# Set-up of a fused attention and FP8 block: weights laid out by the host, latents in two halves, side work inside the first head group

## What was changed

The host lays the weights out as they are used: the no-rope parts of `w_q_b` and `w_kv_b` and the FFN weight turned, the rope and value columns apart, the small vectors in one tensor, the modulation weight in three. The transposes of these weights on TensorE are gone. Layer norm, latents and rms norm run in two halves of 512 tokens; the sums of squares come from ScalarE, straight from PSUM. For group 0's first half, the turned rope columns come from a second projection ("r") with turned weights, and VectorE, not GpSimd, forms the low parts of q. The first scores are issued at step -2 of one list of steps; the second half of the values, the absorbed weights of groups 2 to 4, gate and second modulation are side pieces of group 0. Values are read where they are, without the copy per group. The mask product of the diagonal units is gone: GpSimd writes zeros over the future keys after the exponential, on [128, 4, 128], before the value product.

```diff
+def plan():
+
+    steps = {s: [] for s in range(START, NALL + Y_STEP + T_STEP + 1)}
+
+    def put(at, kind, g, i):
+        steps[at].append((kind, g, i))
+
+    for i in range(HG):
+        put(START + i, "q", 0, i)
+        put(START + i, "r", 0, i)
+    for qt in range(3):
+        for i in maxima_of(qt):
+            put(-4 + qt, "m", 0, i)
+        put(-4 + qt, "q", 0, HG + qt)
+    put(-1, "q", 0, HG + 3)
+    wide_first = (3, 3, 3, 4, 4, 4, 5, 5,  6, 6, 7, 7, 8, 8, 9, 9,
+                  10, 11, 11, 12, 13, 13, 14, 15,  16, 17, 17, 18, 19, 20, 21, 22)
+    wide_then = (0, 0, 1, 1, 2, 2, 3, 3,  4, 5, 5, 6, 6, 7, 8, 8,
+                 9, 10, 10, 11, 11, 12, 13, 13,  14, 15, 16, 17, 18, 19, 20, 21)
+    q_first, q_then = (10, 13, 16, 18, 22, 25, 28, 30), (3, 5, 7, 9, 16, 19, 28, 30)
+    m_first = (22, 23, 24, 25, 26, 27, 27, 28, 29, 30, 31, 32, 33, 34, 34, 35)
+    for i, at in zip(maxima_of(3), (0, 0, 1, 1)):
+        put(at, "m", 0, i)
+    for g in range(NG):
+        for i, at in zip(range(N_EARLY, len(ROWMAX)), wide_then if g else wide_first):
+            put(g * NU + at, "m", g, i)
+        if g < NG - 1:
+            for i, at in enumerate(q_then if g else q_first):
+                put(g * NU + at, "q", g + 1, i)
+            for i in range(N_EARLY):
+                put(g * NU + (16 + i if g else m_first[i]), "m", g + 1, i)
+    for at, what in ((0, ("a", 2)), (1, ("v", 4)), (2, ("v", 5)), (2, ("v", 6)), (3, ("v", 7)), (4, ("a", 3)), (5, ("a", 4)),
+                     (6, ("gate", 0)), (7, ("mod2", 0))) + tuple((8 + i, ("v", NT + i)) for i in range(NT)):
+        put(at, what[0], 0, what[1])
+    last = (NG - 1) * NU
+    put(last + 4, "b", NG - 1, 0)
     for t in range(NT):
-        at = LAST[t] + Y_STEP
-        steps[at].append(("y", t))
-        steps[at + T_STEP].append(("t", t))
+        at = last + LAST[t] + Y_STEP
+        put(at, "y", NG - 1, t)
+        put(at + T_STEP, "t", NG - 1, t)
     return steps
...
+            def drop_future(n):
+
+                g, u = divmod(n, NU)
+                qt = LAST.index(u)
+                pool.wait_ge(*front[0])
+                pool.wait_ge(exp_done, NS + n + 1)
+                four = probs[:, u % NP_, :].rearrange("p (j n) -> p j n", j=HG)
+                nc.gpsimd.affine_select(four, four, [[0, HG], [1, P]], ALU.is_ge, 0.0, base=0,
+                                        channel_multiplier=-1).then_inc(mask_done, 1)
+                in_turn(mask_done, g * NT + qt + 1)
...
+            for s, pieces in STEPS.items():
+                if 0 <= s + LAG < NALL and (s + LAG) % NU in LAST:
+                    drop_future(s + LAG)
...
+            for c in range(NCH):
+                wait_job(f"x{c}1")
+                act.wait_ge(dve_read, 1)
+                act.wait_ge(c_sil, 1)
+                nc.scalar.activation(hT[:, 1, c * CH:(c + 1) * CH], ps[:, BANK[f"x{c}1"], :], ACT.Identity,
+                                     bias=modc[:, 1:2], scale=modp[:, 3:4]).then_inc(act_read, 1)
...
+            for t in range(NT):
+                b = BANK[f"lat{t // 2}"]
+                wait_job(f"lat{t // 2}")
+                for part, (n0, n, square) in enumerate(((0, QL, qn[:, t, :]), (QL, KVL, kcat[:, t, 0:KVL]))):
+                    src = ps[:, b, (t % 2) * 256 + n0:(t % 2) * 256 + n0 + n]
+                    last = nc.scalar.activation(square, src, ACT.Square, scale=float(n) ** -0.5,
+                                                accum_out=sums[:, t // 4, part, t % 4:t % 4 + 1])
+                last.then_inc(sums_ready, 1)
...
+            def latent_heads(c):
+                part = slice(c * CH, (c + 1) * CH)
+                wait_job(f"qT{c}")
+                nc.scalar.activation(qc_hi[:, part], ps[0:QL, BANK[f"qT{c}"], :], ACT.Copy,
+                                     scale=cols[0:QL, 2:3]).then_inc(qc_hi_ready, 1)
+                wait_job(f"kT{c}")
+                b = ps[:, BANK[f"kT{c}"], :]
+                nc.scalar.activation(kT[:, part], b[0:KVL, :], ACT.Copy, scale=cols[0:KVL, 3:4])
+                nc.scalar.activation(k_hi[:, part], b, ACT.Copy, scale=cols[:, 3:4]).then_inc(k_hi_ready, 1)
...
-            pe.wait_ge(in_wqb, 16)
-            for part, (n0, n1) in enumerate(((0, NOPE // 2), (NOPE // 2, NOPE))):
-                for i in range(4):
-                    b = open_job(FIRST_JOB["wqT"] + 4 * part + i)
-                    for hh in range(5):
-                        last = nc.tensor.transpose(b[0:n1 - n0, hh * QL:(hh + 1) * QL], wqb[:, 5 * i + hh, n0:n1],
-                                                   ident[0:QL, 0:QL])
...
-            pe.wait_ge(in_wkvb, 16)
-            for part, (n0, n1) in enumerate(((0, NOPE // 2), (NOPE // 2, NOPE))):
-                for i in range(3):
-                    b = open_job(FIRST_JOB["wkT"] + 3 * part + i)
-                    for hh in range(min(8, NH - 8 * i)):
-                        last = nc.tensor.transpose(b[0:n1 - n0, hh * KVL:(hh + 1) * KVL], wkvb[:, 8 * i + hh, n0:n1],
-                                                   ident[0:KVL, 0:KVL])
...
+            def scores(n):
+                g, u = divmod(n, NU)
+                qt, kt = UNITS[u]
+                b = score_bank(u)
+                if n < NS:
+                    wait_read(pe, ("v3", "v1")[n])
+                else:
+                    pe.wait_ge(exp_done, n + 1)
                 if n == 0:
-                    pe.wait_ge(lo_ready, NCH)
-                if PRE[n] == ("m", 0):
-                    pe.wait_ge(hi_ready, 2 * NCH)
-                piece(0, 0, *PRE[n], n, n, PRE[n - NM] if n >= NM else None, 0)
-            pe.wait_ge(consts, 6)
-            pe.wait_ge(masks, 2)
-            pe.wait_ge(lo_ready, 2 * NCH)
-            pe.wait_ge(act_read, late_read(len(LATE) - 1))
-
-            def scores(g, par, u):
-                qt, kt = UNITS[u]
-                n = g * NU + u
-                b = score_bank(u)
-                pe.wait_ge(exp_done, n + 1)
+                    pe.wait_ge(k_lo_ready, 1)
+                    pe.wait_ge(consts, 6)
                 if u == 0 or (kt == 0 and qt * P == CH):
                     pe.wait_ge(q_lo_done, NTR + g * NPJ + HG * (qt * P // CH + 1))
+                    pe.wait_ge(k_lo_ready, qt * P // CH + 1)
                 if kt == 0:
                     pe.wait_ge(shift_done, g * NT + qt + 1)
-                keys, cols = slice(kt * P, (kt + 1) * P), slice(qt * P, (qt + 1) * P)
-                nc.tensor.matmul(b, k_hi[:, keys], q_hi[par][:, :, cols], start=True, stop=False)
-                nc.tensor.matmul(b, k_hi[:, keys], q_lo[par][:, :, cols], start=False, stop=False)
-                nc.tensor.matmul(b, k_lo[:, keys], q_hi[par][:, :, cols], start=False, stop=False)
-                last = nc.tensor.matmul(b, ones_r[:, :], shift[:, qt, :, :], start=False, stop=(kt < qt))
-                if kt == qt:
-                    last = nc.tensor.matmul(b, ident_bf[:, :], mask_kq[:, :].unsqueeze(1).broadcast_to([P, HG, P]),
-                                            start=False, stop=True)
-                last.then_inc(score_ready, 1)
-
-            def value_product(g, par, u):
+                keys, part = slice(kt * P, (kt + 1) * P), slice(qt * P, (qt + 1) * P)
+                hi, lo = q_hi[g % 2], q_lo[g % 2]
+                nc.tensor.matmul(b, k_hi[:, keys], hi[:, :, part], start=True, stop=False)
+                nc.tensor.matmul(b, k_hi[:, keys], lo[:, :, part], start=False, stop=False)
+                nc.tensor.matmul(b, k_lo[:, keys], hi[:, :, part], start=False, stop=False)
+                nc.tensor.matmul(b, ones_r[:, :], shift[:, qt, :, :], start=False, stop=True).then_inc(score_ready, 1)
...
+                if kt == qt:
+                    pe.wait_ge(mask_done, g * NT + qt + 1)
...
+            def project_turned(b, i):
+
+                if i == 0:
+                    pe.wait_ge(rot_lo, 1)
+                wh, wl = (w[:, i * ROPE:(i + 2) * ROPE] for w in (wrot_hi, wrot_lo))
+                nc.tensor.matmul(b, wh, qc_hi[:, 0:CH], start=True, stop=False)
+                nc.tensor.matmul(b, wh, qc_lo[:, 0:CH], start=False, stop=False)
+                return nc.tensor.matmul(b, wl, qc_hi[:, 0:CH], start=False, stop=True)
...
+            def rope_turned(b, i):
+
+                if i == 0:
+                    dve.wait_ge(in_sin, 16)
                 dve.wait_ge(q_sum, i + 1)
-                V.tensor_tensor(q, b[:, :], tab_cos[:, cols], ALU.mult)
-                V.tensor_tensor(half[KVL:mid, :], b[mid:DK, :], tab_sin[KVL:mid, cols], ALU.mult)
-                V.tensor_tensor(half[mid:DK, :], b[KVL:mid, :], tab_sin[mid:DK, cols], ALU.mult).then_inc(sin_done, 1)
+                V.tensor_tensor(swapped[KVL:DK, i % NSW, :], b[KVL:DK, :], tab_sin[KVL:DK, 0:CH],
+                                ALU.mult).then_inc(sin_done, 1)
...
+            def first_remainder(i):
+
+                dve.wait_ge(q_hi_done, i + 1)
```

(149 more changed lines are left out.)

885 lines of the change are left out of this document (413 added, 472 removed).

## The program it belongs to

```python
mod = (_silu(c) @ wmod).reshape(1, 6, 1, -1)
sa, ca, ga, sb, cb, gb = (mod[:, i] for i in range(6))
ga, gb = (sign(g) * maximum(abs(g), 0.25) for g in (ga, gb))
h = _layernorm(x) * (1 + ca) + sa
# attention: S 1024, 20 heads, NOPE 192, ROPE 64, V_DIM 32, KV_LORA 64, Q_LORA 96
q = (_rmsnorm(h @ w_q_a, g_q_a) @ w_q_b)            # 20 heads x (192 + 64)
ckv = h @ w_kv_a                                    # 64 latent + 64 rope
kv = _rmsnorm(ckv[..., :64], g_kv_a) @ w_kv_b       # 20 heads x (192 + 32)
# rope on the 64 rope columns of q and on k_rope, which all heads share
scores = einsum('bhqd,bhkd->bhqk', q, k) * 256 ** -0.5
attn = softmax(where(causal, scores, finfo.min))
x = x + ga * (einsum('bhqk,bhkd->bhqd', attn, v) @ w_o)
h = _layernorm(x) * (1 + cb) + sb
x = x + gb * (fp8(h) @ fp8(weight).T + bias)
```

## Where the time went without the edit

| What | Before |
|---|---|
| Time, median of 3 (range) | 457.25 us (456.9 to 459.9) |
| Profiled execution, its time / its span | 457.34 us / 455.4 us |
| Busy PE / VectorE / ScalarE / GpSimd | 405.5 / 351.2 / 251.0 / 190.6 us |
| Mean granted TensorE clock | 0.956 |

### One profiled run, no edit

One profiled execution on the slowest core, in us unless ns is written; L12 is line 12 of the kernel. 1 busy time (PEld: TensorE's weight loads), 2 busy tenths in 40 slices (PEclk: granted clock), 3 DMA queues, 4 the chain that ended last, 5 costly groups with the idle time before them and its releaser, 6 DMA issues.

```text
span 455.4 us, 9562 instructions
## 1 busy us (share of the span) xinstructions
PE 405.5 (89%) x3618; PEld 306.0 (67%) x3618; DVE 351.2 (77%) x803; ACT 251.0 (55%) x520; POOL 190.6 (42%) x151
## 2 busy tenths in 40 slices
PE   0694898999999999999999999999999999999813
PEld 0694567677777777777776777777777777777501
DVE  3517745688998688998688997788998678986667
ACT  0163466757677666676567586567587333343150
POOL 0202255968562537553447454348354211111202
PEclk9997979899999999999999999999999999999955
DMA  8990000000000000000000000000000200000002
GB/s 234 213 307 2 1 2 0 1 2 2 0 2 2 1 1 1 2 1 1 1 1 2 2 1 1 3 0 3 2 1 1 94 0 2 2 1 1 1 0 92
DMA packets 7663, 11.28 MB, mean 25 GB/s; under 512 B 2081, under 2 KB 6562, under 8 KB 7458
## 3 DMA queue, kind: packets, MB, share of 16 engines
q1 hardware_dynamic: 5282, 8.72, 6.9%
q10 hardware_dynamic: 2336, 1.97, 1.4%
HBM read 9.64 MB, written 1.05 MB: 23 GB/s over the span
## 4 chain that ended last, share of the span: by engine, by line
PE 78%; DVE 9%; issue 4%; ACT 4%; ACTq 3%; POOL 1%; DVEq 0%
PE ps L814 11%; PE ps L901 10%; PE ps L881 9%; PE ps L884 8%; PE ps L882 8%; PE ps L883 8%; PE ps L825 4%; PE ps L911 4%; PE ps L804 2%; PE ps L886 2%; PE ps L806 2%; PE ps L805 2%; ACTq L504 2%; ACT swapped L557 2%; PE ps L723 1%
## 5 line engine op out<-in xcount | busy, mean ns | idle before, releaser
L636 ACT ACTIVATE probs<-ps 128x512 f32<-128x512 f32 x180 | 106.3, 595 | 130.8 <-PE ps L884 99.0
L414 POOL TENSOR_TENSOR swapped<-swapped,tab_sin 64x512 f32<-64x512 f32 x36 | 48.2, 1339 | 127.6 <-ACT swapped L557 127.6
L1082 DVE CUSTOM_DVE_ANT_0 ps<-ps,mask 128x512 f32<-128x512 f32 (+3 forms) x160 | 77.8, 494 | 20.5 <-PE ps L814 20.2
L814 PE MATMUL ps<-k_hi,q_hi 128*128 128x512 f32 (+2 forms) x240 | 84.2, 394 | 4.2 <-ACT swapped L557 3.7
L881 PE MATMUL ps<-q_hi,k_hi 128*128 128x512 f32 x180 | 76.5, 425 | 0.5 <-ACT probs L636 0.5
L882 PE MATMUL ps<-q_lo,k_hi 128*128 128x512 f32 x180 | 71.2, 396 | 0.0
L884 PE MATMUL ps<-shift,ones_r 128*128 128x512 f32 x180 | 71.2, 396 | 0.0
L883 PE MATMUL ps<-q_hi,k_lo 128*128 128x512 f32 x180 | 71.0, 394 | 0.0
L1154 DVE TENSOR_TENSOR added<-added,probs 128x512 f32<-128x512 f32 x70 | 70.2, 1003 | 0.8
L424 POOL TENSOR_TENSOR q_lo<-q_full,q_hi 128x512 fp32r<-128x512 f32 x40 | 55.8, 1396 | 19.0 <-ACT q_hi L562 16.1
L1162 DVE RECIPROCAL rec<-ps 128x128 f32<-128x128 f32 x40 | 38.3, 956 | 29.1 <-PE ps L911 28.6
(11 more groups left out here) (157 smaller groups left out, 554.2 us busy)
## 6 DMA issues: line engine op xcount, KB each, us to landing
wqb<-in_L_attn_w_q_b_dram SPq DMA_DIRECT2D x1, 1920.0 KB, 16.9
wkvb<-in_L_attn_w_kv_b_dram SPq DMA_DIRECT2D x1, 1120.0 KB, 22.4
x<-_attn_hidden_states_dram SPq DMA_DIRECT2D x2, 512.0 KB, 6.3
wmod<-in_L_wmod_dram ACTq DMA_DIRECT2D x1, 1024.0 KB, 29.4
x<-_attn_hidden_states_dram SPq DMA_DIRECT2D x1, 1024.0 KB, 5.2
out_dram<-oT SPq DMA_DIRECT2D x4, 256.0 KB, 2.3
wo<-in_L_attn_w_o_dram SPq DMA_DIRECT2D x1, 640.0 KB, 27.5
wmod<-in_L_wmod_dram ACTq DMA_DIRECT2D x1, 512.0 KB, 7.5
```

Source lines behind the costliest of these rows:

```text
L636: nc.scalar.activation(probs[:, u % NP_, :], score_bank(u), ACT.Exp, scale=SCALE).then_inc(exp_done, 1)
L814: return nc.tensor.matmul(b[:, 0:wide], q_hi[par][:, j, qt * P:(qt + 1) * P], k_hi[:, k0:k0 + wide], start=True, stop=True)
L1082: last = V.tensor_tensor_reduce(b[:, 0:w], b[:, 0:w], mask[:, CH - w:], 1.0, LOWEST, ALU.add, ALU.max, accum_out=dst)
```

## Timing with the edit

Change in run time: +3.8%.

The changed kernel takes 476.47 us (median of 4 runs, 475.57 to 477.55) against 458.57 us for the kernel before beside it; the ratio is 1.038 (95% interval 1.030 to 1.045). It is slower by 17.9 us. The profiled execution took 476.43 us, its span is 474.7 us.

The account below looks back on a forecast made before the run. It took TensorE's nearly full stream, by its start and its contents, to set the end: 455.4 - 38 (earlier start) + 14 (moved in) - 9 (mask products) + 5 (stalls) = 427 us of span, 429 us of time, range 419 to 440 us.

Parts of the forecast that it names:

- The zeroing should be hidden: GpSimd's zeroing of future keys: about 1.5 us, some 4 us ahead of its value product, so no wait on TensorE.
- 5 us for stalls: Early in group 0, 5 us added because GpSimd has second-half rope, remainders and the new zeroing at once.
- The prediction's own way to a slower kernel: Zeroing takes 4 us or queues behind rope, 1 us more at each of 40 diagonal units: 469 us; slower by over 1%, chance 0.03.
- First scores near 44 us: End of the set-up: savings of 38 us together bring TensorE's first scores from 81.82 us to near 44 us.
- the DMA queue stall: Set-up, ScalarE's DMA queue: the 7.34 us stall goes and gives about 5 us until x is ready.
- the weight transposes: Set-up chain on TensorE: 40 weight transposes go, taking 3.83 us out.
- the halves: Set-up: latents done in halves save about 5 us of a 13.5 us chain that handles all 1024 tokens.
- the block of side work for later groups: Set-up chain: the "late" block, 58.6 to 76.4 us, leaves, saving 18 us before the first scores.
- projections and maxima of the second half: Set-up: about 6 us of second-half projections and maxima no longer stand ahead of the first scores.
- 14 us move in: TensorE's stream gains 12 value products, three absorbed sets, gate and modulation, and one tile of maxima: 14 us in all.
- 40 mask products, 9 us: TensorE's stream loses 40 mask products, each adding 0.23 us: 9 us saved.

## Looking back

### Why the prediction was wrong

It forecast 429 us (419 to 440) and a faster kernel. The kernel took 476.47 us. The span was forecast at 427 us and was 474.7 us: 47.7 us off.

**The main cause of the measured outcome.** What the shorter set-up gave (first scores at 52.8 instead of 81.8 us, 29 us), the first head group, group 0, took back and more: it lasted 113.7 us instead of 67.4. Of these 46.3 us, 19.6 are more work in it, 16.6 are time in which TensorE stood still (18.3 us instead of 1.7), and 10.1 are products at a lower granted clock. Two waits through the in-order queues of other engines carry most of the loss, and two edits of their order alone removed the slowdown:
- GpSimd's queue has 10.9 us of work on the gates and output weights at step 23 of group 0 (a step is one unit of scores), ahead of the zeroing of a unit whose value products TensorE must do next: a wait of 11.8 us. With that chain at step 8 the kernel took 464.07 us, 12.4 us less, and the idle time in group 0 went from 18.3 to 7.1 us.
- ScalarE rounds the last q at step 3, behind the exponential and two copies, while TensorE needs it at step 3: a wait of 1.9 us, behind which the clock was 0.59 for 17 us (the lower of the two levels, 1.2 of 2.4 GHz, in most of it). With the rounding one step earlier as well the kernel took 457.33 us, another 6.7 us less, and the clock was 1.00 from 70 to 90 us. Idle time hardly changed (7.1 to 6.8 us); the low clock in group 0 cost 3.5 instead of 11.9 us. About 5 us of that lie right behind the wait. Another 3.3 us lie in a later stretch that no wait over 0.4 us precedes, and are not shown to come from the rounding. The rounding was not moved without the chain.

Together that is 19.1 us, and the ratio to the kernel before was then 0.997: the set-up was still 28.5 us shorter, and group 0 still 26.9 us longer.

The Trainium skill, "TensorE: Matmul & The Clock Gate", section "HAM oscillation — how this bites in real kernels", describes a matmul stream that waits for its operands and starts its next burst at half clock. Behind the long waits the traces agree: after 11.8 us here, 9.4 us with only the zeroing put into the kernel before, and 7.5 us with the mask product back, products of 512 columns are spaced 0.43 us apart instead of 0.23. Behind short waits it came out both ways. The wait of 1.9 us was followed by the low clock in all three kernels that have it. One of 1.53 us in the changed kernel was followed by a clock of 0.66 for 5 us, and the same wait of 1.54 us, in the kernel with both edits, by 1.00. What decides was not settled.

**"The zeroing should be hidden", with 5 us for stalls: the step that failed.** The prediction took the zeroing of future keys on GpSimd at 1.5 us, two units ahead of its use, and looked at rope and remainders as its neighbours in the queue. The size was on the safe side: it takes 0.64 us (median of 40). The Trainium skill, "GPSIMD Engine Reference", section "3.1 Elementwise — side-by-side cycle accounting", has about 1.8 cycles an element as the best case of a tight loop unrolled four times, and 769 ns measured for 512 elements; the 642 ns measured here for 512 elements a partition are below that, and the measurement decides. What failed was the neighbours: the chain on the gates in the same queue was not seen, though the change puts it there. The prediction's own way to a slower kernel had the zeroing at 4 us, or queueing behind rope, for 1 us at each of 40 units; it was one wait of 11.8 us, behind the gates. The kernel before with only the zeroing put in place of the mask product took 477.01 us: there the chain ends the set-up and the first zeroing waits behind it, TensorE for 9.42 us. Against the 5 us for stalls, idle time and low clock in group 0 took 26.7 us more than before.

**"First scores near 44 us": right in kind, too large.** They came at 52.8 us; 29 us of the forecast 38. Up to the first projection of q for group 0 the forecast was more than met: the DMA queue stall, the weight transposes and the halves were to give 13.8 us, and it came 15.5 us earlier (31.3 instead of 46.8 us). What was too large is the part behind it: 18 us for the block of side work for later groups, and 6 us for projections and maxima of the second half. These overlap, for from the start of that block to the first scores the kernel before took only 23.2 us (58.6 to 81.8), with first-half maxima in it that stay. And the forecast had nothing for the second projections with turned weights, 3.4 us of TensorE's chain there, or for the two second-half projections that still stand ahead of the first scores, 2.7 us. That part went from 35.0 to 21.5 us, 13.5 us less instead of 24. The low clock cost about 4.6 us in it, but 3.4 us before, so it explains little.

**"14 us move in": too small.** The work in group 0 grew by 19.6 us at full speed, although eight mask products left it. A value product was priced at 0.42 us, but that is one of its two records; the two together take 0.73 us, so the 12 cost 3.7 us more:

```profile
95.56 0.80 PE L775 MATMUL ps<-wv,kT 64*128 64x320 f32 x2
96.29 0.50 PE L902 MATMUL ps<-q_hi,k_hi 128*128 128x512 f32 x1
```

Two second-half projections of about 0.7 us each also fall behind the first scores; the rest was not divided. With 9.5 us of TensorE's moved work left out, the kernel with both edits had a group 0 only 4.8 us shorter, because idle time and low clock grew by 4.7 us: part of the moved work fills time that would be idle.

**"40 mask products, 9 us": wrong.** The price of 0.23 us is right as the spacing on the chain of waits, but most of it did not come off the time. Groups 1 to 3 took 67.3 us each with the product, and 68.9, 67.8 and 67.5 us without it. In the kernel with both edits, the product put back for the zeroing cost 2.4 us by the medians, 3.4 us by the ratios, and nothing by the profiled spans, of an execution among the faster five of ten. Without it, TensorE's weight loads waited 2.9 instead of 2.2 us of a group for VectorE to read a PSUM bank, and 2.0 us for the zeroing.

The terms add up: 8.8 us in the set-up, 29.1 us in group 0 (46.3 measured; 14 + 5 - 1.8 forecast), 9.4 us in the rest (+2.0 measured, -7.4 forecast for 32 products), 47.3 of the 47.7 us.

### What to carry to other kernels

Before an operation is given to an engine's in-order queue and TensorE is made to wait for it, read everything that stands ahead of it in that queue, set-up work and one-time chains above all, and put the long ones where the next operation on that queue would wait anyway. When work moves out of a set-up into a stream, price it at the clock that the stream has there, and reckon that a gap of TensorE may cost twice: once for itself, once for the products behind it. When two savings are read from one chain of waits, see that their pieces do not overlap. A product taken off a nearly full engine was hardly a gain here, as waits took its place; the length of equal groups before and after is the quickest test of that.

### What the runs showed of the hardware

- A wait of TensorE of 1.9 us was followed by some 13 us of products at a spacing of 0.43 instead of 0.23 us, in three kernels out of three; with it shortened to 0.66 us the same 20 us held 151 matmuls instead of 112. Waits of 1.53 to 1.74 us went either way: a clock of 0.66 for 5 us behind one (1.53 us, the changed kernel) and 0.77 between 100 and 110 us behind another (1.55 us, the moved work left out), but 1.00 behind one of 1.54 us at the same place as the first and 1.00 behind one of 1.74 us (the moved work left out, at 85 us).
- The zeroing on GpSimd (128x512 f32, in place) took 642 ns in the median and 634 to 1144 ns; the two-input remainder on the same shape took 1358 ns in the mean. One-input operations with two ALU steps on it took 1.94 us, with one 1.50 us.
- A float32 product of 320 columns appears as two records of TensorE, and the two together took 0.73 us; a float32r product of 512 columns is one record, 0.23 us apart from the next.
